# One kernel for a Mamba block, an expert layer and a recurrent layer: the prologue reordered with three convolution tiles on VectorE, and the third widened delta sent earlier

## What was changed

The prologue has another order: the rows that the layer's head needs (p2, then trr) come before those of the expert layer (xn, trn), which go behind the deltas. VectorE makes the convolution of the first three channel tiles with one multiply-add for each of the four taps; the fourth stays on TensorE. Silu runs by tile, and dbc's product takes each tile as it comes. VectorE also makes the first delta and the first u instead of GpSimd. On SyncE the loads of the convolution's matrices go behind smaller ones, the first two dx are sent among B's rows, and for every unit the third dx is sent ahead of C's rows. Waits and an array of weights that go with it are left out below.

```diff
-PROLOGUE = ([("trn", 0, d) for d in range(DT)] + [("trr", 0, d) for d in range(DT)] + [("x", 0, m) for m in range(ET)]
-            + [("cv", 0, m) for m in range(ET)] + [("dbc", 0)] + [("dl", 0, m) for m in range(2)])
+PROLOGUE = ([("trr", 0, d) for d in range(DT)] + [("x", 0, m) for m in range(ET)] + [("cv", 0, ET - 1), ("dbc", 0)]
+            + [("dl", 0, m) for m in range(2)] + [("trn", 0, d) for d in range(DT)])
...
+            sp.dma_start(acol[:], a["acol"]).then_inc(acol_in, 16)
             load_winx(0)
+            load_wx(0)
+            load_wdt(0)
             load_cdiag(0)
...
                 load_b(0, h)
+                widen_delta(h)
             for h in range(2):
                 load_c(0, h)
-            widen_delta(0)
-            widen_delta(1)
+            widen_delta(2)
             for s in range(NU):
                 upto = pace(beside(s))
                 for ct in range(NCT):
                     upto(4 * ct + 3)
-                    if NCT * s + ct + 2 < NCT * NU:
+                    if ct and NCT * s + ct + 2 < NCT * NU:
                         widen_delta(NCT * s + ct + 2)
                 if s + 1 < NU:
                     for h in range(2):
                         load_b(s + 1, h)
+                    widen_delta(NCT * (s + 1) + 2)
                     for h in range(2):
                         load_c(s + 1, h)
...
-                    wait(pe, "xc_ok", n + 1)
+                    wait(pe, "xc_ok", n)
...
-            for name in PROLOGUE:
-                straight(job(-1, name))
+            banks = [open_job(("trr", 0, d)) for d in range(DT)]
+            for t in range(NT):
+                wait(pe, "ln1_ok", t + 1)
+                for d in range(DT):
+                    mm = pe.transpose(banks[d][:, t * P:(t + 1) * P], p2[:, t, d * P:(d + 1) * P], ident[:])
+                    if t == NT - 1:
+                        close(mm, ("trr", 0, d))
+            for m in range(ET):
+                straight(job(-1, ("x", 0, m)))
+            straight(job(-1, ("cv", 0, ET - 1)))
+            pe.wait_ge(wx_in, 16)
+            bank = open_job(("dbc", 0))
+            for k in range(ET):
+                if k < ET - 1:
+                    pe.wait_ge(xc_first, k + 1)
+                else:
+                    job_taken(pe, ("cv", 0, ET - 1))
+                mm = pe.matmul(bank[0:RDBC], wxT[:, k, :], xc[:, xslot(0, k), :], start=(k == 0), stop=(k == ET - 1))
+            close(mm, ("dbc", 0))
+            for m in range(2):
+                straight(job(-1, ("dl", 0, m)))
+            straight(job(-1, ("trn", 0, 0)))
             pe.wait_ge(w_in[1], 16 * 4)
             widen_u(0)
             widen_u(1)
+            straight(job(-1, ("trn", 0, 1)))
...
-            straight(ln1_apply(0, 0))
+            wait(act, "ln1_nb", 1)
+            scale_rows(p2, p3, sm[:, 5, :], sm[:, 7, :], "ln1_ok")
+            wait(act, "ln1_nb", 2)
+            scale_rows(xn[:, 0], p3, sm[:, 1, :], sm[:, 6, :], "ln1_ok")
             act.wait_ge(w_in[0], 16 * 2)
-            for name in PROLOGUE:
-                evict(name)
-                if name == ("trr", 0, DT - 1):
-                    act.wait_ge(acol_in, 16)
-                    act.activation(acol[:].rearrange("p l q -> p (l q)"), acol[:].rearrange("p l q -> p (l q)"), ACT.Exp).then_inc(S["acol_ok"], 1)
-                if name == ("cv", 0, ET - 1):
-                    silu_x(0)
+            for d in range(DT):
+                evict(("trr", 0, d))
+            act.wait_ge(acol_in, 16)
+            act.activation(acol[:].rearrange("p l q -> p (l q)"), acol[:].rearrange("p l q -> p (l q)"), ACT.Exp).then_inc(S["acol_ok"], 1)
+
+            def first_silu(m):
+                own = xc[:, xslot(0, m), :]
+                act.wait_ge(conv_ok, KC * (m + 1))
+                act.activation(own, own, ACT.Silu).then_inc(xc_first, 1)
+
+            evict(("x", 0, 0))
+            load_set(SILU)
+            evict(("x", 0, 1))
+            first_silu(0)
+            evict(("x", 0, 2))
+            evict(("x", 0, 3))
+            for m in (1, 2):
+                first_silu(m)
+            name = ("cv", 0, ET - 1)
+            ins = act.activation(xc[:, xslot(0, ET - 1), :], bank_of(name), ACT.Silu, bias=vec("conv_b", ET - 1))
+            take(ins, name)
+            keep_raw(0)
+            load_set(EXP_LN)
+            evict(("dbc", 0))
+            for m in range(2):
+                evict(("dl", 0, m))
+            for d in range(DT):
+                evict(("trn", 0, d))
...
-                dve.scalar_tensor_tensor(out=sm[:, 6, :], in0=mv1[:, :, 0], scalar=-1.0, in1=sm[:, 1, :], op0=ALU.mult,
-                                         op1=ALU.mult).then_inc(S["ln1_nb"], 1)
                 wait(dve, "ln1_sc", c + 1)
                 dve.scalar_tensor_tensor(out=sm[:, 7, :], in0=mv1[:, :, 0], scalar=-1.0, in1=sm[:, 5, :], op0=ALU.mult,
+                                         op1=ALU.mult).then_inc(S["ln1_nb"], 1)
+                dve.scalar_tensor_tensor(out=sm[:, 6, :], in0=mv1[:, :, 0], scalar=-1.0, in1=sm[:, 1, :], op0=ALU.mult,
                                         op1=ALU.mult).then_inc(S["ln1_nb"], 1)
...
+            for m in range(ET - 1):
+                job_taken(dve, ("x", 0, m))
+                own = xc[:, xslot(0, m), :]
+                dve.tensor_scalar(own, xc0[:, m, 0:TC], vec("conv_w", KC * m), vec("conv_b", m), ALU.mult, ALU.add).then_inc(conv_ok, 1)
+                for k in range(1, KC):
+                    dve.wait_ge(conv_ok, KC * m + k)
+                    dve.scalar_tensor_tensor(out=own, in0=xc0[:, m, k:k + TC], scalar=vec("conv_w", KC * m + k), in1=own, op0=ALU.mult,
+                                             op1=ALU.add).then_inc(conv_ok, 1)
...
+            wait(dve, "relu_ok", 1)
+            wait(dve, "log_ok", 1)
+            dve.tensor_tensor(delta[:, 0, :], delta[:, 0, :], soft[:, 0, :], ALU.add).then_inc(S["delta_ok"], 1)
+            wait(dve, "delta_ok", 1)
+            job_taken(dve, ("cv", 0, ET - 1))
+            dve.tensor_tensor(u[:, 0, :], delta[:, 0, :], xc[:, xslot(0, 0), :], ALU.mult).then_inc(S["u_ok"], 1)
             bx_pair(0)
...
             ln1_roots(0)
-            add_log(0)
-            make_u(0)
+            wait(pool, "u_ok", 1)
             add_log(1)
```

More of the change, by code:

```diff
@@ L277, in straight @@
         pass
-VEC = [("norm_w", NL * DT), ("conv_b", NL * ET), ("f1b", MF), ("bi", DT), ("bh", DT), ("h1b", NCH * MH)]
+VEC = [("conv_w", (ET - 1) * KC), ("norm_w", NL * DT), ("conv_b", NL * ET), ("f1b", MF), ("bi", DT), ("bh", DT), ("h1b", NCH * MH)]
 NVEC = sum(n for _, n in VEC)
@@ L400, in build @@
         q_mul, q_ok, x2_mul, ln2_two, bias_half = sem("q_mul"), sem("q_ok"), sem("x2_mul"), sem("ln2_two"), sem("bias_half")
+        conv_ok, xc_first = sem("conv_ok"), sem("xc_first")
         late_tanh, back_hi, back_lo, back_last = sem("late_tanh"), sem("back_hi"), sem("back_lo"), sem("back_last")
@@ L699, in _ @@
                 sp.dma_start(dst[:], a[name]).then_inc(w_in[0], 16)
+            sp.dma_start(acol[:], a["acol"]).then_inc(acol_in, 16)
             load_winx(0)
+            load_wx(0)
+            load_wdt(0)
             load_cdiag(0)
-            load_wx(0)
-            sp.dma_start(acol[:], a["acol"]).then_inc(acol_in, 16)
-            load_wdt(0)
             for dst, name in ((sel, "sel"), (gather, "gather"), (ddiag, "ddiag"), (wiT, "wiT")):
@@ L1097, in hist @@
             def hist(unit):
-                if unit:
+                if unit == 1:
+                    act.wait_ge(conv_ok, (ET - 1) * KC)
+                    job_ready(act, ("cv", 0, ET - 1))
+                elif unit:
                     for m in (ET - 2, ET - 1):
@@ L1473, in first_sum @@
                     yield end(s, ("out", unit, h))
-                    wait(dve, "ln1_ok", 2 * NT * c + NT)
+                    wait(dve, "ln1_ok", 2 * NT * c + NT if c else 2 * NT)
                     for d in range(DT):
@@ L1527, in _ @@
             straight(ln1_stats(0, 0))
+            dve.wait_ge(w_in[0], 16 * 2)
+            for m in range(ET - 1):
[6 more added lines that the diff above has]
+                                             op1=ALU.add).then_inc(conv_ok, 1)
             wait(dve, "acol_ok", 1)
@@ L1725, in make_u @@
                 wait(pool, "delta_ok", e + 1)
-                wait(pool, "xc_ok", s + 1)
+                wait(pool, "xc_ok", s)
                 wait(pool, "ux_ok", 4 * (e - 1))
@@ L1826, in laid_out @@
         ddiag[n, :, :, n] = x["L0_attn_Dp"].reshape(NL, ET, P)[:, :, n]
-    vectors = dict(norm_w=x["L0_attn_norm_w"], conv_b=x["L0_attn_conv_b"], f1b=x["L0_ffn_b1"][EXPERT],
+    vectors = dict(conv_w=x["L0_attn_conv_w"].reshape(NL, ET, P, KC)[0, 0:ET - 1].transpose(0, 2, 1), norm_w=x["L0_attn_norm_w"], conv_b=x["L0_attn_conv_b"], f1b=x["L0_ffn_b1"][EXPERT],
                    bi=x["L1_attn_bi"], bh=x["L1_attn_bh"], h1b=x["L1_ffn_b1"])
```

## What the kernel has to compute

```python
def _mamba_block(x, norm_w, Win, conv_w, conv_b, Wx, Wdt, bdt, A_log, Dp, Wout):   # T=4096, d=256, ED=512, 16 states
    xn = x * rsqrt(mean(x * x) + EPS) * norm_w
    xc, z = split(xn @ Win.T)
    xc = silu(depthwise_conv(xc, conv_w, width 4, causal) + conv_b)
    dt, Bm, Cm = split(xc @ Wx.T)                     # 64, 16, 16
    delta = softplus(dt @ Wdt.T + bdt)
    hs = scan(exp(delta[..., None] * A), (delta * xc)[..., None] * Bm)   # over time
    return ((hs * Cm).sum(states) + Dp * xc) * silu(z) @ Wout.T

x = L0_attn_x
xn = layernorm(x)
s = xn; s = s + mamba_block_0(s); s = s + mamba_block_1(s)
x = x + s * silu(ffn_0(xn))            # one expert carries all of the weight
xn = layernorm(x)
out = x + rnn(xn) * silu(ffn_1(xn))    # tanh recurrence; eight experts with gelu
```

## Baseline

| | before |
|---|---|
| median of 3 runs | 2219.49 us (2219.03 to 2221.04) |
| the profiled execution, its span | 2217.13 us, 2215.3 us |
| VectorE busy | 2003.5 us, 90% |
| TensorE, ScalarE, GpSimd busy | 83%, 64%, 68% |
| first scan begins | 63.48 us |
| the last scans begin | 2092.6 us |
| DMA engines | nearly all initial loads done by about 25 us |
| VectorE idle before a scan that waited for a third dx | 1.77, 1.63, 1.22, 1.64, 2.06, 2.25 us, in six units |

### Its profile

The page is one execution under the profiler, slowest core; times in us unless marked ns, Lnnn a source line. Parts: engine busy times, 40 slices in busy tenths (PEclk is TensorE's granted clock), DMA queues, the critical chain, the costliest instruction groups (busy, mean ns, idle before and its releaser), DMA issues. The chain is left out here.

```text
span 2215.3 us, 24879 instructions
## 1 busy us (share of the span) xinstructions
PE 1832.1 (83%) x6578; PEld 876.5 (40%) x6578; DVE 2003.5 (90%) x1995; ACT 1408.3 (64%) x2167; POOL 1503.1 (68%) x1190
## 2 busy tenths in 40 slices
PE   5697768889797888889797888978897898866896
PEld 2344323434343344434344344433433344332475
DVE  0899999999999989998999989999999999999756
ACT  3666658657675766757686676767677576756431
POOL 0668787867777667776777677776777677676600
PEclk9899979999999999989999999999999999987899
DMA  3324233433335242343434233352324323143352
GB/s 116 82 60 115 59 99 76 147 83 107 100 81 161 56 141 63 105 144 91 118 87 146 71 119 88 80 172 72 113 67 137 110 63 96 30 131 93 114 182 96
DMA packets 110792, 225.47 MB, mean 102 GB/s; under 512 B 10478, under 2 KB 30702, under 8 KB 108860
## 3 DMA queue, kind: packets, MB, share of 16 engines
q1 hardware_dynamic: 110652, 223.87, 35.3%
HBM read 131.03 MB, written 25.69 MB: 71 GB/s over the span
## 5 line engine op out<-in xcount | busy, mean ns | idle before, releaser
L1414 DVE TENSOR_TENSOR_SCAN ring<-PA,carry,bx 128x512 f32<-128x512 f32 x1024 | 1258.6, 1271 | 90.0 <-ACT PA L1310 78.5
L1740 POOL TENSOR_TENSOR ring<-ring,crep 128x1024 f32<-128x1024 f32 x512 | 1208.3, 2360 | 40.9
L1310 ACT ACTIVATE PA<-dx,acol 128x512 f32<-128x512 f32 x1024 | 690.4, 687 | 493.0 <-DVE ring L1414 446.7
L1402 DVE TENSOR_TENSOR bx<-UX,brep 128x1024 f32<-128x1024 f32 x512 | 617.2, 1208 | 56.0 <-PE UX L904 55.9
L1737 POOL COPY carry<-ring 128x2 f32<-128x2 f32 x512 | 108.0, 211 | 416.0 <-DVE ring L1414 404.5
L904 PE MATMUL UX<-u,sel 128*128 128x512 f32 x512 | 283.3, 638 | 59.8 <-POOL u L1728 39.5
L916 PE MATMUL PY<-ring,gather 128*32 128x512 f32 x2048 | 270.5, 650 | 61.7 <-POOL ring L1740 61.7
L811 PE MATMUL PD<-xc,cdiag 128*128 128x512 f32 x512 | 245.5, 615 | 32.9 <-ACT xc L1212 29.0
L822 PE MATMUL PD<-w,hid 128*128 128x256 f32 x704 | 185.0, 402 | 0.0
L904 PEld LDWEIGHTS UX<-u,sel 128*128 128x128 f32 x512 | 95.1, 200 | 200.9 <-issue 158.3
L811 PE MATMUL PD<-xT,w 128*128 128x512 f32 x352 | 164.6, 603 | 9.8 <-ACT hid L1234 4.9
(11 more groups left out here) (147 smaller groups left out, 1715.8 us busy)
## 6 DMA issues: line engine op xcount, KB each, us to landing
dx<-delta SPq DMA_DIRECT2D x256, 256.0 KB, 3.7
brep<-bc_d SPq DMA_DIRECT2D x64, 256.0 KB, 3.2
crep<-bc_d SPq DMA_DIRECT2D x64, 256.0 KB, 3.1
cdiag<-in_cdiag SPq DMA_DIRECT2D x14, 1024.0 KB, 6.6
p<-in_L_attn_x SPq DMA_DIRECT2D x16, 512.0 KB, 6.7
w<-in_h1w SPq DMA_DIRECT2D x16, 512.0 KB, 5.0
w<-in_h2w SPq DMA_DIRECT2D x16, 512.0 KB, 6.3
winx<-in_winT SPq DMA_DIRECT2D x14, 512.0 KB, 4.8
```

Of the source, the lines that this page charges most:

```text
L1310: act.activation(PA[:, g % 3, :], dx[:, k % 3, :], ACT.Exp, scale=acol[:, layer(s), i:i + 1]).then_inc(S["a_ok"], 1)
L1402: dve.tensor_tensor(bx[:, pair % 3], UX[:, k % 2, :].unsqueeze(1).broadcast_to([P, 2, TC]), brep[:, h:h + 2, :], ALU.mult).then_inc(S["bx_ ...
L1414: dve.tensor_tensor_scan(ring[:, g % RING, :], PA[:, g % 3, :], bx[:, g // 2 % 3, g % 2, :], carry[:, layer(s), i:i + 1], ALU.mult, ALU.ad ...
L1740: pool.tensor_tensor(ring[:, g:g + 2, :], ring[:, g:g + 2, :], crep[:, h:h + 2, :], ALU.mult).then_inc(S["mul"], 1)
```

## A guess before measuring

VectorE was taken to set the pace, behind a serial chain before the first scan. Gains of 18.7 + 3 + 9 = 30.7 us from 2219.5 gave about 2188.5 us, 8 in 10 between 2181 and 2197.

## Timing with the edit

Change in run time: -1.7%.

The changed kernel took 2181.57 us (median of 4 runs, 2179.66 to 2184.16) against 2219.26 us before (the three runs of the table and a fourth): a ratio of 0.9832, 95% interval 0.9815 to 0.9849, or 37.7 us less. The profiled executions differ by 36.8 us of span (2215.3 and 2178.5). The kernel before was run again beside the experiments: its median is 2220.08 us beside the first four, where two of seven executions (3397 and 3689 us) fell in a slow state and are left out, and 2218.04 us beside the last two.

A forecast was written before the change was run, and what follows sets the result against it.

The forecast's parts named there:

- 21.7 for the prologue: Ahead of the first scan: 18.7 us up to the copy of dbc and 3 us from there to the scan.
- the serial chain ahead of the first scan: Everything before 63.48 us, where VectorE idles: whatever shortens it moves the whole rest forward.
- VectorE's convolution is the core of it: In the prologue: four operations of about 0.69 us a tile, some 2.8 us; three tiles end near 27.
- the rows' new order brings x forward by over 3 us: In the prologue: with trr first, the x products may start near 15.8 us instead of 19.07.
- 1 to 3 us ready for this as a risk: In the prologue: 1 to 3 us added if TensorE leaves its pause at its lower clock, or dbc runs so.
- from the copy of dbc to the first scan 3 us are saved: End of the prologue: 13.3 us become about 10.3, above all by dx ahead of B's second half and C's rows.
- the third delta gives 9 us: At unit starts: VectorE's 1.77 us stall in unit 3 and five like it, 10.6 us, of which 9 kept.
- The fear that C's rows would come late: At 15 unit starts: C's rows reach GpSimd late, 3 us each, 45 in all, about 2243; slower was given 0.015.

## Looking back

### Why the prediction was right, and which of its terms were mis-sized

The forecast was 2188.5 us, from a gain of 30.7 (2219.5 less 30.7 is 2188.8; the slip changes nothing); measured were 2181.6 and 37.7, faster as forecast, at the lower end of the range of 2181 to 2197.

**The main cause has two parts of about equal size, and each was measured alone.** Sending the third widened delta of each unit earlier, with nothing else changed, took the kernel from 2220.1 to 2202.3 us: 17.8 us. In six odd units VectorE had stood 1.2 to 2.3 us for that delta, and these waits are gone. The new prologue, with the third delta of the later units back in its old place, gave 2203.5 us: 16.6. Together that is 34.4 of the 37.7 us. The forecast had 9 us for the delta and 21.7 for the prologue, one 8.8 too low and the other 5.1 too high; that the sum still fell within the range owes something to luck, as the two errors partly cancel.

**That the serial chain ahead of the first scan moves everything behind it: right.** The first scan moved from 63.48 to 44.36 us, 19.1 us, where 21.7 was forecast (18.7 to the copy of dbc and 3 behind it). With the prologue alone the first scan came 19.5 us earlier and the last one 16.9; 2.5 us go back in the units between.

**That VectorE's convolution is the core of it: right.** Four operations a tile at 0.69 us were assumed, 2.8 us; measured are 0.54 for the multiply with bias and 0.75 for each of the three multiply-adds, 2.8 us as well, as the two differences cancel. With all four tiles back on TensorE (13.90 us of matmuls) the first scan came 10.4 us later and the kernel took 2191.1 us. The Trainium skill's page "VectorE: DVE Perf Modes", section "The perf-mode tier table", gives `tensor_scalar` on 32-bit values in SBUF twice the plain rate and `tensor_tensor` the plain one, for 2048 elements. The direction agrees with this trace, where the multiply with bias is a `tensor_scalar` and took 0.54 us against 0.69 for the sum of the first delta, a `tensor_tensor`, and 0.75 for the multiply-adds, which have two tensor sources as well; the factor at these 512 elements is 1.3 and 1.4, not 2.

**That the rows' new order brings x forward by over 3 us: true for the start, not for the gain.** x began at 15.47 instead of 19.07, but the first tile was out at 19.26 instead of 21.07. The changed kernel by stretches shows why; in the first stretch TensorE did 5 records in 3.8 us, in the second 13 in 5.3 us. The third number from the end is the granted clock. It says 1.00 in both, but the trace's first record of the clock is at 19.24 us, and the spacing of the matmul records, 0.86 us at first and 0.43 later, shows the first stretch at the lower level:

```profile
core 0: us, PE busy (x) PEld busy (x) DVE busy (x) ACT busy (x) POOL busy (x), PEclk, DMA share, GB/s
...
15.40:19.20 3.80, 3.73 (x5) 1.70 (x6) 0.00 (x0) 0.26 (x2) 0.00 (x0) 1.00 1.01 387
19.20:24.50 5.30, 5.24 (x13) 2.02 (x11) 4.37 (x7) 3.58 (x6) 0.00 (x0) 1.00 0.21 79
```

With the rows put back in the old order x ran in 7.11 us from 19.22, and the first scan was only 1.9 us later. That is one trace against one. In the kernel with the old prologue and only the third delta moved, TensorE did the same as in the kernel before up to x (3.9 us of transposes, then 0.82 us of idleness), and yet x ran at the lower level to 23.3 us, took 9.11 us and gave its first tile at 23.03. In the five traces with the new order, behind 2.1 us of transposes and 2.5 us of idleness, x took 8.54 to 9.98 us and the first tile was out at 18.90 to 19.39. So the order is worth 1.7 to 4.1 us at the first tile (21.07, 21.21 and 23.03 in the old order), and what sets the moment at which the clock rises stays open. The prediction held 1 to 3 us ready for this as a risk, yet its own sum left it mostly out: it put the end of the convolution near 27 (28.5 was measured) and the copy of dbc at 31.5 (32.46). The page "TensorE: Matmul & The Clock Gate" of the Trainium skill, section "What's actually happening", says that the array's resting state is the throttled clock and that activity releases it; the spacing of the records at the start agrees, 0.86 us at first and 0.43 behind 19.2 us.

**That from the copy of dbc to the first scan 3 us are saved: half missed.** It was 1.4 us (13.3 to 11.9). The delta was at hand earlier, as forecast, but for this it had been put in the queue ahead of B's second half, the order that the forecast counted as a gain, and the second product, which stands in VectorE's order ahead of the first scan, waited 2.43 us for that half. With both halves of B sent ahead of the delta the wait was 0.25 us instead of 2.58 and the scan came 1.4 us sooner, in one trace against one (43.77 and 45.19).

**That the third delta gives 9 us: the mechanism right, the size off by a factor of two.** This is the step that missed most. 10.6 us of VectorE's idle time in six odd units were counted and then cut to 9, in the belief that other queued work would fill in. Behind the first scan 17.6 us came, and with the delta moved alone 17.8. Nothing filled in: from its first to its ninth scan each odd unit from 3 to 13 took 14.51 us after and 15.83 to 16.86 before, 11.1 us together, and in full these units shrank by 12.9 us. What the sum left out is the even units between, which have no such stall: units 4, 6, 8 and 10 fell from 122.5 to 121.2 us, 5.2 us in all.

The even units' 1.3 us go with the place of a short stretch in which TensorE's clock is at the lower of its two levels. In the kernel before, the first scan of unit 4 is at 561.04 us, and from 30.7 to 34.1 us behind it the granted clock is 0.50. The stretch around it:

```profile
591.00:596.00 5.00, 4.16 (x6) 1.89 (x7) 5.00 (x5) 3.00 (x7) 4.06 (x3) 0.66 0.46 121
```

VectorE's timeline right behind, 594 to 602 us, has two waits for TensorE:

```profile
598.06 1.23 DVE L1402 TENSOR_TENSOR bx<-UX,brep 128x1024 f32<-128x1024 f32 x1 [0.60 <-PE UX L904]
599.69 2.46 DVE L1414 TENSOR_TENSOR_SCAN ring<-PA,carry,bx 128x512 f32<-128x512 f32 x2 [0.41 <-PE PY L916]
```

The changed kernel from 30 to 35 us behind the first scan of unit 4 (542.32) and of unit 6 (795.27), and from 21 to 36 us behind that of unit 6:

```profile
572.30:577.30 5.00, 4.14 (x10) 1.96 (x11) 5.00 (x5) 4.12 (x8) 4.06 (x3) 1.00 0.50 114
825.30:830.30 5.00, 4.21 (x10) 1.96 (x11) 5.00 (x5) 4.12 (x8) 4.07 (x3) 1.00 0.45 112
816.30:831.30 15.00, 12.29 (x30) 5.26 (x34) 15.00 (x16) 10.63 (x19) 10.08 (x8) 0.89 0.37 106
```

And VectorE's timeline in unit 4, 575 to 583 us:

```profile
578.66 1.21 DVE L1452 TENSOR_TENSOR bx<-UX,brep 128x1024 f32<-128x1024 f32 x1
579.78 2.46 DVE L1464 TENSOR_TENSOR_SCAN ring<-PA,carry,bx 128x512 f32<-128x512 f32 x2
```

The lower stretch has not gone. It lies earlier, 12.8 to 16.2 us behind the first scan in unit 4 and 22.6 to 26.1 in the units 6 to 12, and VectorE does not wait. All eight traces of this case, of the two kernels and six variants, agree. Of their 40 even units from 4 to 12, nine have the lower stretch at 30.7 to 34.3 us; these nine have the two waits, 1.0 us together, and took 122.5 us. The other 31 have it at 12.4 to 26.2 us and not the waits, and took 121.2 us (one of them 121.5). A stall in the unit ahead does not decide it: unit 12 of the kernel before took 121.2 us behind a stall of 2.06, with the new prologue alone unit 4 took 121.2 behind one of 3.34, and in the changed kernel with the third delta sent behind C's rows unit 4 took 122.5 behind none. That the lower clock makes the two waits rests on this agreement; no run moved the clock by itself, and what puts the lower stretch at one place or another stays open.

**What held the third delta up.** Before, it was issued at 435.81 in unit 3, and ScalarE could use it at 443.00. SyncE's timeline in the kernel before, 425 to 445 us, has ahead of it C's rows, a store and five loads, 2.2 MB together, for the stage behind; the first of the five is the last line:

```profile
425.54 3.74 SPq L492 DMA_DIRECT2D crep<-bc_d  x4
429.33 0.59 SPq L571 DMA_DIRECT2D g_d<-p  x1
433.06 0.33 SPq L586 DMA_DIRECT2D p<-x_d  x1
```

Of the 6.5 us from the end of C's rows to the delta's issue SyncE waited 3.1 us for that store to land; after its issue the delta took 7.2 us to use. With the delta sent behind C's rows but ahead of the store and the loads the kernel took 2183.4 us against 2218.0, a ratio of 0.9846, and the changed kernel's is 0.9832. So what is queued for the stage behind was the cause, and C's rows had no part in the stalls; no run parts the late issue from the slow landing. The page "DMA: Bandwidth & Descriptors" of the Trainium skill, section "Queues, rings and completion order", says that on each DMA engine descriptors are consumed in ring order; 7.2 us to use behind the loads, against 3.7 us to landing for the median delta in the page before, are in line with it.

**The fear that C's rows would come late** to GpSimd was unfounded. In unit 3 C's rows were issued 1.8 us ahead of the first scan in both kernels (425.54 for 427.35, 408.32 for 410.13), and GpSimd's idle time ahead of its products with them is 40.9 us in both. From its first to its ninth scan no unit of the changed kernel took over 0.01 us longer than before.

### What to carry to other kernels

Look in the trace for the small transfer that feeds the engine which sets the pace, and see what bulk loads stand ahead of it in its queue: moving it ahead of 2.2 MB of loads and the wait for a store was worth as much here as a rewritten prologue (17.8 and 16.6 us). In a serial prologue, give part of a long run of matmuls to an engine that idles there, and let each tile go on as it comes. After moving a transfer forward, check what it was moved ahead of: B's second half became the last to come.

### What the runs showed that was not expected

- An even unit took 122.5 us where a short stretch of TensorE's lower clock lay 31 to 34 us behind its first scan, and 121.2 where it lay earlier. Units 9 and 10 together went from 256.1 to 252.6 us, though the stall in them was 1.6 us.
- Unit 0 went the other way: it took 127.3 us for 125.6, and the granted clock over it was 0.91 for 0.96. Whether the clock is the cause was not tested.
- Starting TensorE 3.6 us earlier brought the first result only 1.8 us earlier, since the products ran at half the rate until about 19.2 us. In the old order of the rows, with the same work ahead of them, they ran at half the rate until 23.3 us in one trace and not at all in another.
